# Two programs behind a branch on the core's number in an eight-core transformer layer

## The diff under test

Cores 0 to 3 now take tiles 0 to 8 of sequences 0 to 3, and cores 4 to 7 tiles 9 to 15 of the same sequences. An early core (9 own tiles) makes K and V for its own 9 tiles only and handles its tokens in three parts of 384. A late core (7 own tiles) makes K and V for all 16 and handles its own in parts of 512 and 384. Own tiles are contiguous, so the pairs of tiles above the diagonal are left out: 45 pairs in an early core, 91 in a late one. Each program has its own memory map, timetable, rotation of PSUM banks and order of the sum loads; both are built, and each engine branches on the core's number at its start. Two smaller changes go with it: ScalarE makes the second half of each first normalization (`norm_half`), and the quantization writes the sign straight into the weight's place, where one VectorE instruction joins the comparison and the minimum.

```diff
-OWN = [[15, 12, 11, 8, 7, 4, 3, 0], [14, 13, 10, 9, 6, 5, 2, 1]]
...
+class Late:
+
+    EARLY = False
+    TILES = [15 - i for i in range(16)]
+    NQ = 7
+    PARTS = [(0, 4), (4, 7)]
+    RING = [2, 3, 4, 7]
+    AVB = [5, 6]
+    NP = 6
+    PS = 512
+    KG = [(0, 512), (512, 512), (1024, 512), (1536, 512)]
+    OFF, STEP = 31, 3.69
+    SQ_D, BND_D, MAX_D, EXP_D, MASK_D, ADD_D, HL_D, DEN_D, AO_D = 6, 17, 3, 1, 3, 8, 13, 20, 10
+    BQ, RT, BO = 21, 24, 27
+    T1H, T1A, T1S, T1B = 13, 20, 41, 92
+    VLAG = 10
+    SUMS_A, SUM_FROM, SUM_STEP = 34, 22, 1.22
+    SUM_REL = [[8, 40, 68], [8, 40, 68]]
+    CQ = {3: ["w"], 5: ["w"], 8: ["s"], 11: ["s"], 14: ["s"], 17: ["s"], 24: ["w"], 26: ["w"], 30: ["w"], 31: ["w"]}
+    SUM_D = 2.25
+    FIRST = [(fc, 0) for fc in range(8)] + [(fc, 1) for fc in range(8)]
+    STRETCH = 8
+    DW = {6: 0, 7: 1}
+
+
+
...
+class Early:
+
+    EARLY = True
+    TILES = [8 - i for i in range(9)]
+    NQ = 9
+    PARTS = [(0, 3), (3, 6), (6, 9)]
+    RING = [2, 3, 4]
+    AVB = [5, 6, 7]
+    NP = 8
+    PS = 384
+    KG = [(0, 384), (384, 384), (768, 384)]
+    OFF, STEP = 36, 6.4
+    SQ_D, BND_D, MAX_D, EXP_D, MASK_D, ADD_D, HL_D, DEN_D, AO_D = 8, 23, 5, 1, 4, 11, 17, 18, 12
+    BQ, RT, BO = 29, 33, 36
+    T1H = None
+    VLAG = 99
+    SUMS_A, SUM_FROM, SUM_STEP = 18, 12, 1.3
+    SUM_REL = [[10, 44, 76], [10, 58]]
+    CQ = {0: ["s"], 1: ["s"], 2: ["s"], 3: ["s"], 4: ["s"], 5: ["s"], 18: ["w"], 22: ["w"], 36: ["w"], 38: ["w"],
+          45: ["w"], 47: ["w"]}
+    SUM_D = 2.5
+    FIRST = [(fc, p) for fc in range(4) for p in range(2)] + [(fc, 2) for fc in range(4)]
+    STRETCH = 4
+    DW = {}
+
+
+def plan(C):
...
+    C.NK = len(C.TILES)
+    C.NPT = len(C.PARTS)
+    C.W = [(b - a) * 128 for a, b in C.PARTS]
+    C.P0 = [a * 128 for a, b in C.PARTS]
+    C.TO = C.NQ * 128
+    C.NKG = len(C.KG)
+    C.GRP = [("k", c, w) for c, w in C.KG] + [("q", c, w) for c, w in zip(C.P0, C.W)]
+    assert len(C.GRP) == 6
...
+    C.CHUNK, C.FIRSTC, C.LASTC = [], [], []
+    for p, (a, b) in enumerate(C.PARTS):
+        C.FIRSTC.append(len(C.CHUNK))
+        for k in range(nk - 1, b - 2, -1):
+            C.CHUNK.append((p, [(k, C.W[p])]))
+        part = [(k, (k - a + 1) * 128) for k in range(b - 2, a - 1, -1)]
+        while part:
+            take = [part.pop(0)]
+            if part and take[0][1] + part[0][1] <= C.PS:
+                take.append(part.pop(0))
+            elif len(part) > 1 and take[0][1] + part[1][1] <= C.PS:
+                take.append(part.pop(1))
+            C.CHUNK.append((p, take))
+        C.LASTC.append(len(C.CHUNK) - 1)
...
+                def norm1(i):
+                    v.wait_ge(sem["rst"], 2 * i + 2)
+                    if i >= 2:
+                        v.wait_ge(sem["tp"], 2 * (i - 1))
+                        v.wait_ge(sem["xa"], i - 1)
+                    v.tensor_scalar(out=nmr(i), in0=mvc(i)[:, 0:1], scalar1=rsc(i), scalar2=-1.0,
+                                    op0=ALU.mult, op1=ALU.mult).then_inc(sem["nmv"], 1)
+                    v.tensor_scalar(out=L.lnb(i)[:, 0:1024], in0=stg(i)[:, 0:1024], scalar1=mvc(i)[:, 0:1],
+                                    scalar2=rsc(i), op0=ALU.subtract, op1=ALU.mult).then_inc(sem["xn"], 1)
...
+                def norm_half(i):
+                    s.wait_ge(sem["nmv"], i + 1)
+                    if i >= 2:
+                        s.wait_ge(sem["tp"], 2 * (i - 1))
+                    s.activation(out=L.lnb(i)[:, 1024:2048], in_=stg(i)[:, 1024:2048], func=AF.Identity,
+                                 scale=rsc(i), bias=nmr(i)).then_inc(sem["xa"], 1)
...
+                def quant(k):
+                    n = C.STI[("w", k)]
+                    v.wait_ge(sem["sgn"], k + 1)
+                    for buf, o in L.wq(k):
+                        inst = v.scalar_tensor_tensor(out=buf, in0=stg(n)[:, o:o + buf.shape[1]],
+                                                      scalar=TC[1 if k < 64 else 2], in1=buf,
+                                                      op0=ALU.is_ge, op1=ALU.min)
+                    inst.then_inc(sem["qf"], 1)
...
+                def sign(k):
+                    n = C.STI[("w", k)]
+                    s.wait_ge(*stw(n))
+                    if k in (0, 64):
+                        s.wait_ge(sem["thrv"], NTHR * (k // 64 + 1))
+                    slot_free(k)
+                    for buf, o in L.wq(k):
+                        inst = s.activation(out=buf, in_=stg(n)[:, o:o + buf.shape[1]], func=AF.Sign, scale=SGN_S,
+                                            bias=TB[1 if k < 64 else 2])
+                    inst.then_inc(sem["sgn"], 1)
...
+        late = programs(Late, LateMap(AR, AR32))
+        early = programs(Early, EarlyMap(AR, AR32))
+
+        def by_core(n):
+            def run(eng):
+                core = eng.partition_id()
+                with eng.If(core < 4):
+                    early[n](eng)
+                with eng.Else():
+                    late[n](eng)
+            return run
 
         block = stk.enter_context(nc.Block())
-        block.sync(sync_program)
-        block.gpsimd(gpsimd_program)
-        block.vector(vector_program)
-        block.scalar(scalar_program)
-        block.tensor(tensor_program)
+        block.sync(by_core(0))
+        block.gpsimd(by_core(1))
+        block.vector(by_core(2))
+        block.scalar(by_core(3))
+        block.tensor(by_core(4))
 
...
-        cons = np.concatenate([cols(bqkv[:D]), cols(bqkv[D:2 * D]), cols(bout), cols(b1), cols(b2), flags], axis=1)
...
+        b, kind = c % 4, (Early if c < 4 else Late)
+        rows = np.concatenate([np.arange(g * 128, g * 128 + 128) for g in kind.TILES])
+        meta.append((b, kind, rows))
+        xg = np.zeros((16, 128, D), dtype=np.float32)
+        xg[:kind.NK] = x[b][rows].reshape(kind.NK, 128, D)
+        xt = np.zeros((16, 128, TMAX), dtype=np.float32)
+        xt[:, :, :kind.TO] = x[b][rows[:kind.TO]].T.reshape(16, 128, kind.TO)
+        in_maps.append({"xg": xg, "xtr": xt, "cons": cons, "cbf": cbf, "bvr": bvr,
+                        "wvr": wvr, "wkq": wkq, "wor": wor, "w12": w12})
 
```

More of the change, by code:

```diff
@@ L76 @@
[L76 to L88, removed]
@@ new lines, in plan, with take @@
+def plan(C):
[7 more added lines that the diff above has]
+    assert len(C.GRP) == 6
+    nk = C.NK
+    after = [[(0, 0)], []]
+    for i in range(2, nk):
+        after.append(([(i - C.VLAG, 1)] if i >= C.VLAG else []) + [(i - 1, 0)])
+    g1 = max(0, nk - C.VLAG)
+    rest = [(nk - 1, 0)] + [(i, 1) for i in range(g1, nk)] + [(i, g) for g in (2, 3) for i in range(nk)]
+    C.VAFTER = after
+    C.VORD = [c for cs in after for c in cs] + rest
+    C.VIDX = {c: n for n, c in enumerate(C.VORD)}
+    C.NV = len(C.VORD)
+    assert C.NV == 4 * nk
+    C.CHUNK, C.FIRSTC, C.LASTC = [], [], []
[12 more added lines that the diff above has]
+        C.LASTC.append(len(C.CHUNK) - 1)
+    C.NCH = len(C.CHUNK)
+    C.NG = C.NCH * H
+    diag = lambda p, k: C.PARTS[p][0] <= k < C.PARTS[p][1]
+    C.MASKN = [sum(diag(p, k) for k, _ in s) for p, s in C.CHUNK]
+    C.MASKED = [[diag(p, k) for k, _ in s] for p, s in C.CHUNK]
+    C.MASKC = [sum(C.MASKN[:c + 1]) for c in range(C.NCH)]
+    C.LASTUSE = []
+    for kind, c0, w in C.GRP:
+        if kind == "q":
+            C.LASTUSE.append(C.LASTC[C.P0.index(c0)])
+        else:
+            C.LASTUSE.append(max(c for c, (_, s) in enumerate(C.CHUNK) if any(c0 <= k * 128 < c0 + w for k, _ in s)))
+    addn = []
+    for c, (p, s) in enumerate(C.CHUNK):
+        if c == C.FIRSTC[p]:
+            addn.append(0)
+        elif c == C.FIRSTC[p] + 1 and s[0][1] < C.W[p]:
+            addn.append(1 + len(s))
+        else:
+            addn.append(len(s))
+    C.ADDN = addn
+    C.ADDC = [sum(addn[:c + 1]) for c in range(C.NCH)]
+    C.ADDH = C.ADDC[-1]
+    C.S_AT = {PER * (h + 1) + C.OFF + int(C.STEP * c): h * C.NCH + c for h in range(H) for c in range(C.NCH)}
+    C.V_AT = {PER * (h + 1) + C.OFF + int(C.STEP * (c + AVLAG)): h * C.NCH + c
+              for h in range(H) for c in range(C.NCH)}
+    assert len(C.S_AT) == len(C.V_AT) == C.NG
+    C.B_END = PER * H + C.OFF + int(C.STEP * (C.NCH + AVLAG)) + 1
+    C.BND_AT = {PER * h + 16 * (k + 1) + C.BND_D: 6 * h + k for h in range(H) for k in range(6)}
+    C.HL_AT, C.DEN_AT = {}, {}
+    for h in range(H):
+        for p in range(C.NPT):
+            at = PER * (h + 1) + C.OFF + int(C.STEP * C.LASTC[p]) + C.HL_D
+            while at in C.HL_AT:
+                at += 1
+            C.HL_AT[at] = C.NPT * h + p
+            C.DEN_AT[at + C.DEN_D] = C.NPT * h + p
+    C.ND = C.NPT * H
+    assert len(C.DEN_AT) == C.ND
+    nr = len(C.RING)
+    last = {}
+    C.SLOT, C.PREV = {}, {}
+    cnt = 0
+    def take(key, reader, value):
+        nonlocal cnt
+        if key == ("d", C.ND - 1):
+            cnt = nr - 1
+        r = cnt % nr
+        cnt += 1
+        C.SLOT[key] = C.RING[r]
+        C.PREV[key] = last.get(r)
```

(183 more changed lines are left out.)

1717 lines of the change are left out of this document (832 added, 885 removed).

## The computation

```python
def _L0_attn_ref(x, w_qkv, b_qkv, w_out, b_out):
    qkv = x @ w_qkv + b_qkv
    q, k, v = jnp.split(qkv, 3, axis=-1)
    q, k, v = (to_heads(q), to_heads(k), to_heads(v))
    attn = jnp.einsum('bhqd,bhkd->bhqk', q, k) * scale
    causal = jnp.tril(jnp.ones((T, T), dtype=bool))
    attn = jnp.where(causal[None, None], attn, jnp.asarray(-jnp.inf, dtype=attn.dtype))
    attn = jax.nn.softmax(attn, axis=-1)
    out = jnp.einsum('bhqk,bhkd->bhqd', attn, v)
    return out.transpose(0, 2, 1, 3).reshape(B, T, C) @ w_out + b_out

def _L0_ffn_ref(x, w1, b1, w2, b2):
    def absmean_quant(w):
        scale = jnp.mean(jnp.abs(w))
        mask = (jnp.abs(w) >= scale * 0.7).astype(w.dtype)
        return jnp.sign(w) * mask
    h = jnp.einsum('bsd,fd->bsf', x, absmean_quant(w1)) + b1
    h = jax.nn.gelu(h, approximate=False)
    return jnp.einsum('bsf,df->bsd', h, absmean_quant(w2)) + b2

x = x + _L0_attn_ref(_layernorm(x), w_qkv, b_qkv, w_out, b_out)
x = x + _L0_ffn_ref(_layernorm(x), w1, b1, w2, b2)
```

## Where the time went without the edit

| | |
|---|---|
| time, median of 3 runs | 1862.68 us (lowest 1862.15) |
| profiled execution | 1865.03 us |
| its span, slowest core | 1863.5 us (cores 1856.2 to 1863.5) |
| granted TensorE clock, cores | 0.983 to 0.985 |
| PE busy (TensorE matmul) | 1761.7 us, 95% |
| PEld busy (weight load) | 805.9 us, 43% |
| DVE busy (VectorE) | 954.5 us, 51% |
| ACT busy (ScalarE) | 931.0 us, 50% |
| POOL busy (GpSimd) | 236.4 us, 13% |
| DMA traffic | 354.75 MB, mean 190 GB/s |

### Its profile

How to read it: one execution, slowest core, us unless ns; L and a number is a source line. 1 busy time by engine, 2 the same in 40 slices (tenths; PEclk the granted TensorE clock), 3 DMA queues, 4 the chain that set the end, 5 groups by cost and what they waited for, 6 DMA issues and landing times.

```text
span 1863.5 us, 27314 instructions; the slowest of 8 cores (1856.2 to 1863.5 us)
## 1 busy us (share of the span) xinstructions
PE 1761.7 (95%) x8372; PEld 805.9 (43%) x8372; DVE 954.5 (51%) x1575; ACT 931.0 (50%) x1128; POOL 236.4 (13%) x406
## 2 busy tenths in 40 slices
PE   3799999999999999989979999999999999999999
PEld 1454444444444444434324444444444444444444
DVE  4742124776676776776696343334333443443442
ACT  1321335767777776754445777775444223322330
POOL 0001000232332322344430000000000000000000
PEclk8999999999999999999989999999999999999999
DMA  8836895465555645587956899895445555556541
GB/s 192 223 113 120 249 253 176 125 176 147 133 158 151 167 134 150 162 141 186 301 183 199 298 307 300 303 307 202 159 148 177 192 183 203 188 174 203 203 161 65
DMA packets 62587, 354.75 MB, mean 190 GB/s; under 512 B 7536, under 2 KB 8176, under 8 KB 27632
## 3 DMA queue, kind: packets, MB, share of 16 engines
q1 hardware_dynamic: 39168, 285.23, 45.7%
q0 software_dynamic: 13632, 46.67, 13.6%
q10 hardware_dynamic: 9648, 21.11, 3.2%
HBM read 370.28 MB, written 16.78 MB: 208 GB/s over the span
## 4 chain that ended last, share of the span: by engine, by line
PE 77%; DVE 8%; DMA 6%; issue 5%; ACT 2%; POOL 2%; DVEq 0%; ACTq 0%; POOLq 0%; SPq 0%
PE ps L1054 24%; PE ps L1045 23%; PE ps L885 13%; PE ps L861 10%; PE ps L901 2%; PE ps L917 2%; DMA ST<-xg 2%; DVE Z L438 1%; DMA Z<-xtr 1%; DMA R<-xtr 1%; DVE small L460 1%; DVE Z L414 1%; DVE R L570 1%; DMA Z<-wvr 1%; DVE small L368 1%
## 5 line engine op out<-in xcount | busy, mean ns | idle before, releaser
L1054 PE MATMUL ps<-R,Z 128*128 128x512 bf16 x2048 | 442.2, 379 | 0.0
L1045 PE MATMUL ps<-Z 128*128 128x512 bf16 x1920 | 421.3, 383 | 6.8 <-DVE Z L615 6.8
L766 ACT ACTIVATE sgn<-ST,small 128x2048 bf16<-128x2048 f32 x128 | 255.7, 1998 | 296.8 <-DVE Z L554 290.5
L885 PE MATMUL ps<-R,Z 128*128 128x512 bf16 x1536 | 400.1, 381 | 0.0
L548 DVE TENSOR_SCALAR Z<-ST,small 128x1024 bf16<-128x1024 f32 x248 | 177.6, 758 | 348.9 <-PE ps L1054 171.1
L697 ACT ACTIVATE ST<-ST 128x2048 f32<-128x2048 f32 x128 | 243.9, 1906 | 125.1 <-PE ps L861 85.3
L1054 PEld LDWEIGHTS ps<-R,Z 128*128 128x128 bf16 x2048 | 200.4, 98 | 241.6
L1045 PEld LDWEIGHTS ps<-Z 128*128 128x128 bf16 x1920 | 189.2, 99 | 239.1 <-issue 16.8
L861 PE MATMUL ps<-Z,R 128*128 128x512 bf16 x1024 | 227.8, 384 | 3.6 <-DMA Z<-wvr 2.2
L885 PEld LDWEIGHTS ps<-R,Z 128*128 128x128 bf16 x1536 | 149.4, 98 | 157.4 <-issue 2.5
L734 ACT ACTIVATE Z<-ps,small 128x512 bf16<-128x512 f32 (+1 forms) x320 | 194.6, 640 | 43.0 <-PE ps L901 29.2
(11 more groups left out here) (104 smaller groups left out, 1016.1 us busy)
## 6 DMA issues: line engine op xcount, KB each, us to landing
ST<-w SPq DMA_DIRECT2D x256, 1024.0 KB, 6.6
ST<-xg SPq DMA_DIRECT2D x16, 1024.0 KB, 7.3
Z<-wkq POOLq DMA_DIRECT2D x32, 512.0 KB, 10.0
Z<-wvr POOLq DMA_DIRECT2D x16, 512.0 KB, 13.0
Z<-x2d ACTq DMA_DIRECT2D x16, 512.0 KB, 7.8
y<-Z ACTq DMA_DIRECT2D x32, 256.0 KB, 7.0
x2d<-R POOLq DMA_DIRECT2D x30, 256.0 KB, 7.6
R<-wor POOLq DMA_DIRECT2D x14, 512.0 KB, 17.1
```

The lines of the kernel that those rows point to most:

```text
L766: s.activation(out=sgn, in_=stg(n), func=AF.Sign, scale=SGN_S, bias=TB[1 if k < 64 else 2]).then_inc(sem["sgn"], 1)
L885: inst = t.matmul(bank(qc % 2), w[:, dc * 128:(dc + 1) * 128], xt(dc)[:, c0:c0 + 512], start=(dc == 0), stop=(dc == 15))
L1045: inst = t.matmul(bank((32 + f) % 7), w1q(fc, dc), x2n(dc, th), start=(dc == 0), stop=(dc == 15))
L1054: inst = t.matmul(bank(2 * (j % 4) + tt), w1q(64 + 4 * j + q, c), hg(16 * q + c, tt), start=(q == 0 and c == 0), stop=(q == 3 and c == 15))
```

## Expected

TensorE's matmul columns were taken to set the end, on the late cores: 1863 - 124 + 18 + 8 + 12 - 6 = 1771 us, with early cores about 1760. Predicted 1770 us, between 1742 and 1808.

## Measured

New time over old: 0.9607, so faster.

The changed kernel takes 1788.64 to 1789.59 us in its undisturbed runs, the kernel before 1862.15 to 1862.68: the ratio is 0.9607 (95% interval 0.9585 to 0.9628), about 73 us less. Runs in which one half of the chip's cores had a lowered clock are left out (the median over all runs, 1855.11 us, holds two of them).

What follows compares the result with a forecast made beforehand.

Steps and rivals of the forecast that it cites:

- narrower matmuls: Early cores' FFN loops and projection: plus 124 us, and a little more because matmuls have 384 columns.
- forecast as minus 14: Late cores' output projection: its part of the minus 124 us, as it and both FFN loops shrink by an eighth.
- the projection's added columns: Early cores' output projection: its part of the plus 124 us forecast for FFN and projection together.
- loads that no longer hide: Early cores: loads that V's shorter matmul work no longer covers, plus 15 us.
- the term for waits in attention: Late cores' attention: ScalarE and VectorE get 26% more exponentials and sums, so waits grow, plus 8 us.
- 18 were forecast: Late cores' attention: 19 more pairs add 2.0 us of columns a head, Q gives back 0.9; plus 18 us.
- The first FFN loop's plus 12 for loads: Late cores' first FFN loop: it wants a megabyte per 6.0 us beside the sums, plus 12 us.
- 6 us saved: Late cores' start: halving the first normalization, behind which TensorE waits 36.6 us, gives back 6 us.
- a few us at most: Start of each engine's program: the branch on the core's number costs a few us at most.

## Review

### Why the prediction came near, and where it was wrong

**The main cause is as forecast: fewer matmul columns on the cores that set the end.** The count was 121 units of work per core before (a unit is one 128-token tile through a 2048x2048 weight) and some 113.5 after, worth 104 us. The slowest core became 76 us shorter, the late ones 111 (core 4 against the slowest before). With the K and V columns that an early core no longer computes (7 of 16 tiles) put back as repeated matmuls, and nothing else, the slowest core went from 1787.1 to 1968.3 us and the other early ones became 172 to 178 us longer: the removed columns are worth 172 to 181 us there, out of 194 by their count. The ninth own tile (ten units, 138 us by the count) and a crossing into the FFN that came out 29 us dearer than forecast take most of that back, and the smaller attention adds its share.

**The step that failed: which cores set the end.** The prediction had the late cores at 1771 us and the early ones at about 1760, so that the late ones set the time. In the profiled run they end at 1742 to 1752 us, and the early ones at 1781 to 1787. Its 1770 us was 19 us short, and that it came so near is in part luck: the cores that it named ended 19 us or more before their forecast there, and the others 21 to 27 us behind theirs. Stage by stage, against its terms:

- Early core: the crossing came out 29 us dearer, the FFN loops with the end 11 (plus 121.8 us, of which 5 lie behind the issue of the last store, 7.2 us before the end where it was 2.4), attention 9 dearer, and V with the first normalization 20 cheaper. That is 29 us, where some 3 were allowed for narrower matmuls.
- Late core: attention came out 48 us cheaper, V with the first normalization 19 dearer, the crossing 16 dearer (forecast as minus 14, measured as plus 2.1), the FFN loops 6 cheaper.

The two largest of these:

- *The early cores' crossing from attention to the FFN, forecast as the projection's added columns, some 14 us, came out as plus 42.9.* The prediction charged 15 us for loads that no longer hide, but behind V, where it didn't come: V and normalization fell by 100.2 us, not 80. The cost stands in the crossing. There 14 output-weight loads of 512 KB and the last three residuals are issued on one queue (GpSimd's) within 25 us of the last K and Q, and an early core's last head is short. DMA is busy all the time (share 0.95 to 1.02 from 575 to 611 us), the residual issued at 584.4 us lands 26 us later, and TensorE stands for 20.1 us. The six sums that the first threshold still needs are tied to the projection's first groups, so they start behind that stall, at 611.8 us, and three of them wait for loads issued only then. With the three residual loads on ScalarE's queue alone the stall fell to 2.7 us and the time stayed (1786.5 us median), as the threshold now waited 16.9 us; with the sums taken in attention as well the kernel took 1772.9 us. So 16 us of the missing gain stood in the order of these loads and sums: the crossing took 171.6 us instead of 198.0, 16.5 more than before the change where 14 were forecast, and attention, which now holds more of the sums, took 8.4 us of that back. The Trainium skill (DMA: Bandwidth & Descriptors, Queues, rings and completion order) says that each DMA engine takes turns between the queues it has work for; the trace agrees, as three residual loads on ScalarE's queue landed in 9.2 us at the median beside the same burst, where the three behind the weights on GpSimd's had needed 25.4.
- *In the late cores the term for waits in attention had the wrong sign.* K, Q and attention were to grow by 26 us, 8 of them waits, and shrank by 21.9. TensorE was to wait more, and is idle for 2.0 us of 495.4, where it was 28.7 of 517.3. The kernel before had 28.1 us of waits there for VectorE to read the one PSUM bank that bounds, denominators and a threshold's sum shared; the new program rotates them through the scores' banks, and the waits are gone. That piece of the diff was not in the sum at all. No run changes it alone, so that it is the cause is read from the two traces and not shown by an experiment. The other 13 us are busy time, which rose by 4.9 us where 18 were forecast; this wasn't followed up, and the traces show only that the mean granted clock of the stretch was 0.99 before and 1.00 after.

The first FFN loop's plus 12 for loads was nearly right: on the late core it takes 411.2 us, 7.8 more than seven eighths of the 461.0, and TensorE waits 9.5 us in it for quantized weights. It did not wait for them before, and the prediction had the quantization on engines for which TensorE doesn't wait in the loops.

**The first normalization was forecast as 6 us saved.** On the kernel before, the halving together with the joined quantization costs about 10 us, and on the slowest core K and Q start 8 us later: one engine more takes part in each tile, and the staging buffer is held until both are done. On four of the eight cores K and Q start no later than before, so this is a cost of the slowest cores and not of each. Which of the two changes carries it was not tried.

**The branch, forecast as a few us at most, was right in size for the kernel's time**: alone it costs 6 us, nearly all of it on the cores of the second arm, where K and Q start 9.8 us later on the mean. These are now the late ones, off the end. It is also most of what made their first stage longer: in the changed kernel K and Q start 11.4 us later there, on the mean of the four, than on the same cores before.

**Ruled out:** that the late cores' traffic slows the early ones by much. With the late cores idle, the early ones' mean span fell by 3 us in one run and by 1 us in another.

**What stays open:** with the columns put back, K, Q and attention grew by 76 us and not by 97. 14.6 us of the difference are idle time of TensorE that closed; the busy time rose by 90.9 us for 592 more matmuls, where 163 ns for each would be 97, and those 6 us weren't followed up. A wait of 17 us for the second normalization at the start of their first FFN loop (6.8 us in the kernel before) stayed in every version, and nothing was tried against it.

### What to carry to other kernels

When work is split unevenly so that the totals match, each program has its own critical stretch: add up every stage of every program, and take the time from the worse one, since a stage that shrinks also shrinks what it used to hide. Before calling a stall's removal a gain, look for the next wait on the same burst of loads; here removing the first of two gave 2 us, and both together 16 us of 1789. And read a large diff for what changes which buffer waits for which: 28 us of waits for one PSUM bank ended where the program began to rotate it, more than any of the small terms in the sum, though no run shows that piece alone.

### What the runs showed of the hardware that was not expected

- The two arms of a branch on the core's number don't start alike. With the same program in both, the first load is issued at 2.5 to 2.7 us in the first arm (cores 0 to 3) and at 5.7 to 6.1 us in the second (cores 4 to 7), where it is at 1.1 us on every core without the branch; the first transposes start at 15.2 to 18.2 and 21.6 to 23.1 us, without the branch at 14.0 to 16.3.
- A stall costs more than its length. TensorE stood from 592 to 611.4 us, and its granted clock, 1.00 before 575 us, was 0.61 in that stretch and 0.86 in the next 28.6 us, in which it worked again for 22.5 us. The 112 matmuls behind the stall took 21.0 us, 188 ns each, where the same shape costs 163 ns in the FFN loops: an estimate of 2.8 us lost. The Trainium skill (TensorE: Matmul & The Clock Gate, What's actually happening) has two levels, 1.2 and 2.4 GHz, between which activity decides; the trace agrees, with a clock that falls once TensorE has nothing to do. Here are the stretches of core 3 in the changed kernel:

```profile
560.00:575.00 15.00, 11.83 (x75) 6.45 (x72) 12.08 (x30) 10.55 (x23) 9.15 (x19) 1.00 0.75 113
575.00:592.00 17.00, 12.09 (x67) 6.33 (x65) 9.22 (x20) 6.30 (x13) 7.63 (x14) 0.90 1.02 170
592.00:611.40 19.40, 0.00 (x0) 0.00 (x0) 1.29 (x3) 0.54 (x2) 0.00 (x0) 0.61 0.95 175
611.40:640.00 28.60, 22.47 (x120) 12.44 (x121) 14.39 (x28) 15.86 (x22) 12.80 (x18) 0.86 0.89 285
```

And the matmuls behind the stall (start, length):

```profile
611.43 21.01 PE L1241 MATMUL ps<-AR 128*128 128x384 bf16 x112 [20.14 <-DVE AR L778]
```
